# First-choice blocks of a mixture of experts write the output plainly, with the base rebuilt in the block

### Which function is being tuned?

```python
h = tok_ref(x, W)                                   # (4, 4096, 256)
h = h + attn_ref(layernorm(h), ...)
tokens = layernorm(h)
rw, re = top_k(softmax(tokens @ router_w.T), 2);  rw = rw / rw.sum(-1)
out = tokens
for e in range(8):
    out = out + combine[:, e:e+1] * (gelu(tokens @ w1[e] + b1[e]) @ w2[e] + b2[e])
return h + out
```

### What was edited?

The base store is gone from the row tiles. Each scattered row's tail carries two more numbers, sd and mean of its second layernorm. A first-choice block sums the high and low parts of its loaded rows into `y` (VectorE), rebuilds the base as `row * (1 + sd) + mean` (ScalarE), and adds the gated expert result from PSUM (VectorE); its indirect DMA then writes the output rows without accumulation. For these blocks ScalarE, not VectorE, copies the transposed rows. Second-choice blocks compute as before and accumulate. The transposes alternate between banks 0 and 5, the down products between banks 3 and 6. In the last steps before the blocks, some small router and layernorm work is issued at other places in the step.

```diff
-XR = 2 * D + 4
+XR = 2 * D + 8
...
+        def block_turn_at(n):
+
+            return bank[5 * (n % 2)][:, :].bitcast(F16)
+
+        def down_at(n, hh):
+
+            return half(3 * (1 + n % 2), hh)
...
-            def store_base(t):
-                sp.wait_ge(h_added, t + 1)
-                sp.dma_start(out[row_tile(t), :], h_b[:, t % RING, :]).then_inc(out_stored[t % RING], 16)
...
                     sp.wait_ge(gates_made, n - UC + 1)
+                    sp.wait_ge(base_made, min(n - UC + 1, SETS[1][0]))
...
             def finish_rows(t):
-                s = t % 4
-                hi_ = h_b[:, t % RING, :]
-                act.activation(hi_, hi_, ACT.Identity, scale=norm_by2[:, 0, s:s + 1], bias=norm_by2[:, 1, s:s + 1])\
-                   .then_inc(h_added, 1)
...
+            def base(n):
+                r = n % YR
+                act.wait_ge(rows_summed, n + 1)
+                for hh in range(2):
+                    o = y[r][:, hh * D:hh * D + D]
+                    ins = act.activation(o, o, ACT.Identity, scale=tail(xg[n % UC], 2)[:, hh:hh + 1],
+                                         bias=tail(xg[n % UC], 3)[:, hh:hh + 1])
+                ins.then_inc(base_made, 1)
...
+                if n < SETS[1][0]:
+                    turned_block(n)
                 if 0 <= n - 1 < NBLOCKS:
                     gelu(n - 1)
                 if n < NBLOCKS:
                     tanh(n)
-                if 0 <= n - 2 < NBLOCKS:
+                if n < SETS[1][0]:
+                    base(n)
+                if SETS[1][0] <= n - 2 < NBLOCKS:
                     keep_y(n - 2)
...
+            def sum_rows(n):
+                x = xg[n % UC]
+                dve.wait_ge(xg_in[n % UC], 16 * (n // UC) + 16)
+                if n >= YR:
+                    dve.wait_ge(y_stored[n % UC], before_last(n))
+                dve.tensor_tensor(y[n % YR].rearrange("p (h d) -> p h d", h=2), x[:, :, 0:D], x[:, :, D:2 * D], ALU.add)\
+                   .then_inc(rows_summed, 1)
+
+            def add_expert(n):
+                r = n % YR
+                dve.wait_ge(base_made, n + 1)
+                dve.wait_ge(down_made, n + 1)
+                for hh in range(2):
+                    o = y[r][:, hh * D:hh * D + D]
+                    ins = dve.scalar_tensor_tensor(out=o, in0=down_at(n, hh), scalar=gate[:, r, hh:hh + 1], in1=o,
+                                                   op0=ALU.mult, op1=ALU.add)
+                ins.then_inc(y_made, 1)
+
             def slot(n):
-                if n < NBLOCKS:
+                if SETS[1][0] <= n < NBLOCKS:
                     turned_block(n)
+                if n < SETS[1][0]:
+                    sum_rows(n)
                 if 0 <= n - 1 < NBLOCKS:
                     split_g(n - 1)
                 if n < NBLOCKS:
                     gates(n)
+                if 0 <= n - 2 < SETS[1][0]:
+                    add_expert(n - 2)
...
                     pool.indirect_dma_start(out, bass.IndirectOffsetOnAxis(row_at[:, r, hh:hh + 1], 0),
-                                            y[r][:, hh * D:hh * D + D], None, compute_op=ALU.add)\
+                                            y[r][:, hh * D:hh * D + D], None,
+                                            compute_op=ALU.add if second(n) else ALU.bypass)\
```

More of the change, by code:

```diff
@@ L105, in build @@
         rstd = sb("rstd", [P, 4], F32)
-        norm_by = sb("norm_by", [P, 2, 4], F32)
+        norm_by = sb("norm_by", [P, 4], F32)
+        norm_by2 = sb("norm_by2", [P, 4], F32)
         st2 = sb("st2", [P, 4, 6], F32)
@@ L110, in build @@
         rstd2 = sb("rstd2", [P, 4], F32)
-        norm_by2 = sb("norm_by2", [P, 2, 4], F32)
+        back2 = sb("back2", [P, 2, 4, 2], F32)
         k2s = sb("k2s", [P, 2], F32)
@@ L244, in build @@
         p2_used, p1_used, r_q_made = sem("p2_used"), sem("p1_used"), sem("r_q_made")
-        var2_made, sd2_made, rstd2_made, h_added = sem("var2_made"), sem("sd2_made"), sem("rstd2_made"), sem("h_added")
+        var2_made, sd2_made, rstd2_made = sem("var2_made"), sem("sd2_made"), sem("rstd2_made")
         xn2_made, xn2_hi_made, xn2_lo_made = sem("xn2_made"), sem("xn2_hi_made"), sem("xn2_lo_made")
@@ L252, in build @@
         ranks_read = sem("ranks_read")
-        out_stored = [sem(f"out_stored{n}") for n in range(RING)]
         stage_in = [sem(f"stage_in{n}") for n in range(3)]
@@ L261, in build @@
         down_made, y_made = sem("down_made"), sem("y_made")
+        rows_summed, base_made = sem("rows_summed"), sem("base_made")
+        y2_made, xT2_made = sem("y2_made"), sem("xT2_made")
         y_stored = [sem(f"y_stored{n}") for n in range(UC)]
@@ L318, in p_free, with y_ready, xT_ready @@
             return u - 1 if u >= LAST + 2 else u
+        def y_ready(eng, n):
+            if second(n):
+                eng.wait_ge(y2_made, n - SETS[1][0] + 1)
+            else:
+                eng.wait_ge(y_made, n + 1)
+        def xT_ready(eng, n):
+            if second(n):
+                eng.wait_ge(xT2_made, n - SETS[1][0] + 1)
+            else:
+                eng.wait_ge(xT_made, n + 1)
+        def block_turn_at(n):
+            return bank[5 * (n % 2)][:, :].bitcast(F16)
+        def down_at(n, hh):
+            return half(3 * (1 + n % 2), hh)
         def row_tile(t):
@@ L364, in load_h @@
                 if t >= RING:
-                    sp.wait_ge(out_stored[t % RING], 16 * (t // RING))
+                    sp.wait_ge(xn2_made, t - RING + 1)
                 sp.dma_start(h_b[:, t % RING, :], h_rows[row_tile(t), :]).then_inc(h_in[t % RING], 16)
-            def store_base(t):
-                sp.wait_ge(h_added, t + 1)
-                sp.dma_start(out[row_tile(t), :], h_b[:, t % RING, :]).then_inc(out_stored[t % RING], 16)
             def load_piece(j):
@@ L437, in _ @@
                     load_h(u + 3)
-                if 0 <= u - 6 < ALL:
-                    store_base(u - 6)
                 for j in pieces_at(s - ALL - 8):
@@ L651, in turn_block @@
                     pe.wait_ge(m_ready, B)
-                if n >= 1:
-                    pe.wait_ge(xT_made, n)
+                if n == 1:
+                    pe.wait_ge(q_rooted, ALL // 4)
+                    pe.wait_ge(norms_rooted, B)
+                if n >= 2:
+                    xT_ready(pe, n - 2)
                 pe.wait_ge(xg_in[n % UC], 16 * (n // UC) + 16)
-                o = bank[0][:, :].bitcast(F16)
+                o = block_turn_at(n)
                 for hh in range(2):
@@ L670, in up @@
                     pe.wait_ge(p1_used, ALL)
-                pe.wait_ge(xT_made, n + 1)
+                xT_ready(pe, n)
                 if n >= 2:
@@ L683, in down @@
                 pe.wait_ge(g_split, n + 1)
-                if n >= 1:
-                    pe.wait_ge(y_made, n)
+                if n >= 2:
+                    y_ready(pe, n - 2)
                 for hh in range(2):
-                    o = half(3, hh)
+                    o = down_at(n, hh)
                     for f in range(DC):
@@ L714, in _ @@
                     route((u - 10) // 4)
-                if s % 4 == 0 and 0 <= u - 12 < ALL:
+                if s <= ALL and s % 4 == 0 and 0 <= u - 12 < ALL:
                     ranks((u - 12) // 4)
@@ L725, in _ @@
                     add_kx(s - 6)
+                if s >= ALL and s % 4 == 3 and 0 <= u - 11 < ALL:
+                    ranks((u - 11) // 4)
                 if 0 <= s - 4 < ALL:
@@ L774, in normalise @@
                 act.activation(xn32[:, t % 2, :], h_a[:, t % HA, :], ACT.Identity, scale=rstd[:, t % 4:t % 4 + 1],
-                               bias=norm_by[:, 1, t % 4:t % 4 + 1]).then_inc(xn_made, 1)
+                               bias=norm_by[:, t % 4:t % 4 + 1]).then_inc(xn_made, 1)
                 act.wait_ge(xn_made, t + 1)
@@ L864, in normalise_2 @@
                 act.activation(xn2_32[:, t % 2, :], h_b[:, t % RING, :], ACT.Identity, scale=rstd2[:, s:s + 1],
-                               bias=norm_by2[:, 1, s:s + 1]).then_inc(xn2_made, 1)
+                               bias=norm_by2[:, s:s + 1]).then_inc(xn2_made, 1)
             def finish_rows(t):
-                s = t % 4
-                hi_ = h_b[:, t % RING, :]
-                act.activation(hi_, hi_, ACT.Identity, scale=norm_by2[:, 0, s:s + 1], bias=norm_by2[:, 1, s:s + 1])\
-                   .then_inc(h_added, 1)
                 act.wait_ge(xn2_made, t + 1)
@@ L910, in keep_y, with turned_block @@
                 for hh in range(2):
-                    ins = act.activation(y[n % YR][:, hh * D:hh * D + D], half(3, hh), ACT.Copy,
+                    ins = act.activation(y[n % YR][:, hh * D:hh * D + D], down_at(n, hh), ACT.Copy,
                                          scale=gate[:, n % YR, hh:hh + 1])
-                ins.then_inc(y_made, 1)
+                ins.then_inc(y2_made, 1)
+            def turned_block(n):
+                act.wait_ge(xg_turned, n + 1)
+                if n >= UC:
```

(39 more changed lines are left out.)

### Where does the old version spend its time?

The page is one execution under the profiler, slowest core; times in us unless marked ns, Lnnn a source line. Parts: engine busy times, 40 slices in busy tenths (PEclk is TensorE's granted clock), DMA queues, the critical chain, the costliest instruction groups (busy, mean ns, idle before and its releaser), DMA issues. The chain is left out here.

```text
span 1752.2 us, 45299 instructions
## 1 busy us (share of the span) xinstructions
PE 1531.1 (87%) x13769; PEld 1348.7 (77%) x13769; DVE 1144.8 (65%) x3867; ACT 1070.9 (61%) x2756; POOL 818.8 (47%) x672
## 2 busy tenths in 40 slices
PE   7899999999999999899998677717999988998894
PEld 6899878898888989789896555516887777777783
DVE  6455547788768787877877876745665555555552
ACT  1577758787867878778887566623454444444442
POOL 0011111143333333333334333454788887888887
PEclk9999989999999999999999778858999999999997
DMA  3333322344334444434422543357888888888886
GB/s 102 109 91 92 90 66 86 96 132 128 120 109 126 128 130 123 126 111 127 131 88 92 164 142 108 109 165 151 132 145 140 143 137 133 137 144 136 144 137 92
DMA packets 175271, 212.99 MB, mean 122 GB/s; under 512 B 21440, under 2 KB 148544, under 8 KB 174912
## 3 DMA queue, kind: packets, MB, share of 16 engines
q1 hardware_dynamic: 121856, 139.03, 27.5%
q0 software_dynamic: 53184, 71.08, 24.2%
HBM read 100.68 MB, written 109.35 MB: 120 GB/s over the span
## 5 line engine op out<-in xcount | busy, mean ns | idle before, releaser
L1477 POOL DMA_INDIRECT out<-y_all,row_at x284 | 455.2, 1603 | 118.7 <-issue 59.4
L1458 POOL DMA_INDIRECT xs_rows<-xrow,slot_u x256 | 263.4, 1029 | 293.7 <-DVE slot_u L1247 212.9
L278 PE MATMUL bank<-w_tok,x_hi 128*128 128x256 f32 x1024 | 306.6, 299 | 42.8 <-DVE m_at L1177 11.1
L1452 POOL TENSOR_TENSOR k4acc<-k4acc,k 128x256 f32<-128x256 f32 x124 | 97.9, 790 | 435.3 <-ACT k L789 434.6
L279 PE MATMUL bank<-w_tok,x_lo 128*128 128x256 f32 x1024 | 293.5, 287 | 0.0
L280 PE MATMUL bank<-w_tok,x_hi 128*128 128x256 f32 x1024 | 293.0, 286 | 0.0
L895 ACT ACTIVATE g_all<-bank,col 128x256 f32<-128x256 f32 x284 | 119.1, 470 | 219.6 <-PE bank L280 219.5
L278 PEld LDWEIGHTS bank<-w_tok,x_hi 128*128 128x128 f32 x1024 | 200.1, 195 | 50.0 <-issue 34.2
L279 PEld LDWEIGHTS bank<-w_tok,x_lo 128*128 128x128 f32 x1024 | 200.5, 196 | 0.6
L280 PEld LDWEIGHTS bank<-w_tok,x_hi 128*128 128x128 f32 x1024 | 200.1, 195 | 0.0
L278 PE MATMUL bank<-xT_all,w 128*128 128x256 f16 x568 | 158.0, 278 | 22.0 <-issue 20.6
(11 more groups left out here) (226 smaller groups left out, 4667.3 us busy)
## 6 DMA issues: line engine op xcount, KB each, us to landing
x_raw<-x_in SPq DMA_DIRECT2D x128, 288.0 KB, 2.9
xg_all<-xs_rows SPq DMA_DIRECT2D x142, 258.0 KB, 3.5
h_rows<-h_a SPq DMA_DIRECT2D x128, 128.0 KB, 1.7
h_b<-h_rows SPq DMA_DIRECT2D x128, 128.0 KB, 2.8
out<-h_b SPq DMA_DIRECT2D x128, 128.0 KB, 2.7
xs_rows<-xnT SPq DMA_DIRECT2D x18, 258.0 KB, 3.9
out<-y_all,row_at POOLq DMA_INDIRECT x284
xs_rows<-xrow,slot_u POOLq DMA_INDIRECT x256, 2.9
```

The source lines that it names most:

```text
L278: eng.matmul(o, hi, w_hi, start=first, stop=False, skip_group_check=free)
L1452: pool.tensor_tensor(k4acc[:, p, :], k4acc[:, p, :], k4[:, t % 2, :], ALU.add).then_inc(k4_added, 1)
L1458: pool.indirect_dma_start(xs_rows[x], bass.IndirectOffsetOnAxis(slot_u[:, t // 4 % 2, t % 4, x:x + 1], 0), xrow[:, t % RING, :].bitcast(F3 ...
L1477: pool.indirect_dma_start(out, bass.IndirectOffsetOnAxis(row_at[:, r, hh:hh + 1], 0), y[r][:, hh * D:hh * D + D], None, compute_op=ALU.add)\
```

### What were the times without the change?

| What | Value |
|---|---|
| median of 3 runs | 1752.17 us (1749.12 to 1756.66) |
| profiled execution: time, span | 1754.43 us, 1752.2 us |
| busy over the span: TensorE, VectorE, ScalarE, GpSimd | 87%, 65%, 61%, 47% |
| 1300 to 1400 us (blocks): TensorE, VectorE, ScalarE, GpSimd busy | 91.48, 57.53, 47.15, 84.02 us |
| same stretch: granted TensorE clock, DMA share | 1.00, 0.87 |

### What was predicted before the run?

It took GpSimd's 3.81 us a block as the old bound and TensorE's 3.42 us as the new, taken as 3.45. Gains of 26 us in first-choice blocks and 4 us before them gave 1752 - 30 = 1722 us, range 1702 to 1744.

### What happened to the run time?

The changed kernel takes 1698.01 us (median of 4 runs, 1697.14 to 1698.47); the kernel before took 1753.72 us beside it. The profiled execution took 1697.82 us, its span is 1696.0 us, 56.2 us less than before.

What follows compares the result with a forecast made beforehand.

Steps and rivals of the forecast that it cites:

- Main cause, foreseen: Block stage: GpSimd's accumulating transfers set 3.81 us a block; plain ones need about 2.52 us, so GpSimd no longer limits.
- The second-choice blocks: Second half of the block stage: these blocks still accumulate, so nothing is gained there.
- TensorE's floor: First-choice blocks: TensorE limits at 3.42 us a block, taken as 3.45 instead of 3.81, gaining 26 us over 71 blocks.
- The second pairs of banks: PSUM banks in the block stage: the second pair only helps reach TensorE's 3.42 us a block.
- The work that moved into the blocks: First-choice blocks: VectorE needs about 3.1 us a block before waits; ScalarE takes the copy and two passes, staying below.
- the ring of six output buffers: First-choice blocks: the six output buffers are held from the sum to the landed store, which is tight.
- The strongest way to the other side: First-choice blocks: ScalarE-VectorE chain, ring held longer, needs over 3.95 us a block, giving 1762 us; chance of slower 0.05.
- TensorE bounds most of that stage, so they are free: Before the blocks: dropping 128 base stores and 128 ScalarE passes gains nothing until about 1050 us.
- 4 us for the tail: End of the stage before the blocks, with its VectorE and ScalarE chains: dropped stores and passes gain 4 us.

### Why was the prediction wrong: the bottleneck was right, three sizes were not?

**Main cause, foreseen.** The changed kernel took 1698.01 us, 3.2% less than before, mainly because the first-choice blocks no longer accumulate into the output. GpSimd set the pace of the block stage with its accumulating indirect transfers, and the plain write took that away. In the kernel before, a transfer kept GpSimd 1.55 to 1.81 us and was followed by 0.30 us, two for each block, which made 3.81 us a block. A plain one takes 0.96 us in most cases. With the write made plain in the kernel before and nothing else (its rows then lack the base), the 71 first-choice blocks took 248.8 us in place of 284.1; the whole change takes 248.4. With accumulation put back into the changed kernel they took 281.9 us, and the kernel 1734.14 us instead of 1698.01. So nearly all of the 35.7 us that the first-choice blocks gained, of 56.2 us in all, comes from this one switch. The second-choice blocks, which still accumulate, took 274.2 us before and after, as foreseen.

A rival is that the transfers' landing, and not GpSimd, set the old pace: the DMA engines were busy for 0.87 of it, and the profile's chain of work that ended last names the landings. GpSimd's waits before its output transfers in the kernel before, 1250 to 1450 us (in total, times, longest), and the first transfer of the stage speak against it:

```profile
POOL out L1477 <- issue: 18.9, 62, 0.3
POOL out L1477 <- DMA out<-y_all,row_at: 12.2, 40, 0.3
POOL out L1477 <- ACT y_all L911: 3.3, 3, 2.7
1193.96 1.61 POOL L1477 DMA_INDIRECT out<-y_all,row_at  x1 [19.56 <-ACT y_all L911]
```

All but 3 of 105 transfers followed the one before after 0.3 us, the gap that stands there without a wait too, so GpSimd was never held up by a landing; and a transfer takes as long when GpSimd had been idle for 19.56 us.

**First step that failed: TensorE's floor.** The prediction read 3.42 us a block from two neighbouring blocks of the kernel before, as TensorE's own pace, took 3.45 and so gained 26 us. The floor is 3.28 us: at that pace TensorE is busy 100.00 of 100 us. The trace of before held it, in the start of the transposes between the two blocks:

```profile
1384.00 0.61 PE L658 MATMUL bank<-ident,xg_all 128*128 128x128 f16 x8
```

From 1380.45 over 1384.00 to 1387.29 us the two blocks took 3.55 and 3.29 us. In the first of them the weight load of the first product came 0.25 us late; the second ran at the pace of the changed kernel. A mean spacing inside a stage that another engine paces is not a floor. 71 x (3.45 - 3.28) = 12 us of missed gain; some 2 us of it are lost again in the slow first blocks of the stage, with which the averages are 4.00 us a block before and 3.50 after.

**The second pairs of banks.** The prediction gave the second banks, for turned rows and for down products, no gain of their own, and beside the plain write alone they have none: that kernel has single banks and the same pace. In the changed kernel they are needed all the same: with single banks it took 1718.91 us and its first-choice blocks 265.2 us, and TensorE waited for VectorE's additions to leave the bank of the down products (6.0 us in 22 waits between 1250 and 1400 us, none with two banks).

**The work that moved into the blocks** was sized well. VectorE is busy 86.62 and ScalarE 88.01 of 100 us, both below TensorE, and the ring of six output buffers held nobody up noticeably (0.2 us of waiting). The strongest way to the other side, that a chain of copy, sum, base and addition over both engines needs more than 3.95 us a block, did not come. The Trainium skill, ScalarE: Activation LUTs, section "What ACT_TABLE_LOAD costs", gives an ACTIVATE with a pointer bias 280 ns + 0.833 ns a column, and 93 ns more for a second pointer operand, an estimate of 586 ns for each half of the rebuilt base. The trace agrees: 594 ns.

**Second step that failed: "TensorE bounds most of that stage, so they are free".** The prediction put the base stores and ScalarE's base passes ahead of the blocks at nothing. Removing the pass gained time in the middle of the stage in which TensorE was over 96% busy. Without base pass and base store, the kernel before finished the tokenizer's products 11.7 us earlier (908.8 for 920.5 us), and took 1733.43 us. With only the store removed it took 1752.28 us beside 1753.34 us: the 16.8 MB of stores had been free. That the pass cost this time is shown. How it did is read from the waits: the pass, 0.60 us of every step, stood in ScalarE's queue ahead of a copy for which VectorE waited 29.7 us between 300 and 900 us (11.6 without the pass), and TensorE waited for VectorE's attention sums in 20 short waits, 5.3 us in all, that are gone without it. TensorE's idle time there fell from 20.9 to 10.5 us. A busy share of 96% is not 100%.

**Third step that failed: 4 us for the tail.** The prediction gave the stretch between tokenizer and blocks 4 us, for the stores and passes; the moved router and layernorm work was not priced at all. With its old order put back, the changed kernel took 1710.83 us, and its blocks began 10.9 us later. There ScalarE had waited 30.9 us (8 times) for VectorE's variances with all its later work behind, and TensorE 18.8 us (8 times) for VectorE's choice of experts; in the new order these are 1.5 and 1.3 us. Which of the moves earned how much stays open. The second and the third step together give the 20.5 us by which the blocks begin earlier: removing the base work from the kernel before gave 12.9 and the moves the other 7.6, or, undone in the changed kernel, 10.9. How much falls to each depends on which is taken away first, and single executions differ by a few us.

### What carries over to other kernels?

An indirect DMA that accumulates can cost the engine that issues it half as much again as a plain one (here 1.55 us against 0.96 us), so where each destination row has a first writer, let that one write plainly and bring the base along. When work moves to an engine that then reads a PSUM bank later, a second bank can be what keeps TensorE fed. An instruction on an engine with slack is not free for that alone: look at what stands behind it in the queue and who waits for that. A floor for an engine must be read where that engine runs without gaps, not between two events of a stage that another one paces.

### What did the hardware show that was not expected?

- The accumulating transfer's time on GpSimd is nearly a constant: 1550 ns at least and 1552 ns in the middle, and 1.61 us for the very first one, with no other into the output in flight; a plain one of 128 output rows takes 954 ns at least and 960 ns in the middle. The Trainium skill, DMA: Bandwidth & Descriptors, section "SWDGE vs HWDGE vs iDMA", says that a DMA from GpSimd has its descriptors computed by software on GpSimd, and that, of DMAs from GpSimd and those with descriptors from hardware, only the former can accumulate. Whether building or handing over the descriptors takes the longer time, no run here shows.
- Accumulation also holds the DMA engines longer. Their share in first-choice blocks fell from 0.87 to 0.55, while the bytes moved rose from 140 to 164 GB/s, and over the span the queue of GpSimd's transfers fell from 24.2% to 18.5% for the same 71 MB, which went in 39,552 packets in place of 53,184. The plain write alone does this: with nothing else changed in the kernel before, the share is 0.58 at 164 GB/s, and the queue has 18.0% and 39,552 packets.
- Taking 16.8 MB of stores out of the longest stage (its traffic from 300 to 900 us fell from 120 to 103 GB/s) changed no time: the ratio is 0.9995.
